# Decoder layer on eight cores: self-attention queries, keys and logits as fp32 products, diagonal by GpSimd products, x added on TensorE, all loads on SyncE's queue

**Profiler page.** How to read it: one execution, slowest core, us unless ns; L and a number is a source line. 1 busy time by engine, 2 the same in 40 slices (tenths; PEclk the granted TensorE clock), 3 DMA queues, 4 the chain that set the end, 5 groups by cost and what they waited for, 6 DMA issues and landing times.

```text
span 177.1 us, 3825 instructions; the slowest of 8 cores (172.8 to 177.1 us)
## 1 busy us (share of the span) xinstructions
PE 154.5 (87%) x1113; PEld 137.1 (77%) x1113; DVE 119.7 (68%) x331; ACT 95.0 (54%) x266; POOL 22.2 (13%) x33
## 2 busy tenths in 40 slices
PE   6269975386959997999999999999999999999874
PEld 6159653174849985888999999999999999999533
DVE  0151789956383696778987897688878778964532
ACT  3033623442306466578668766865966786675001
POOL 3025003400188800000000000000000000000020
PEclk9999999758576996999999999999999999999999
DMA  3889965000000000000000000000000000000000
GB/s 91 236 280 302 314 187 149 6 4 0 2 0 2 0 4 0 0 0 4 4 0 4 0 0 0 4 2 0 6 0 0 4 2 0 4 0 0 0 0 19
DMA packets 6849, 7.20 MB, mean 41 GB/s; under 512 B 749, under 2 KB 5934, under 8 KB 6830
## 3 DMA queue, kind: packets, MB, share of 16 engines
q1 hardware_dynamic: 6686, 6.44, 12.1%
q10 hardware_dynamic: 144, 0.52, 1.0%
HBM read 6.89 MB, written 0.07 MB: 39 GB/s over the span
## 4 chain that ended last, share of the span: by engine, by line
PE 76%; DVE 10%; issue 6%; DMA 4%; POOL 1%; ACT 1%; DVEq 1%; POOLq 0%; ACTq 0%
PE ps_zy L567 18%; PE ps_t L557 13%; PE ps_s L544 8%; PE ps_s L545 7%; PE ps_s L548 7%; DMA x_in<-in_x 4%; PE ps_s L567 3%; DVE xn L876 2%; PE ps_t L400 2%; PE ps_zy L524 2%; PE ps_s L471 2%; PE ps_zy L593 2%; DVE e_pick L922 2%; POOL rstd L285 1%; PE ps_s L360 1%
## 5 line engine op out<-in xcount | busy, mean ns | idle before, releaser
L808 ACT ACTIVATE pt_hi<-ps_t 128x512 fp32r<-128x512 f32 x64 | 33.1, 517 | 27.3 <-PE ps_t L557 26.7
L1017 DVE TENSOR_REDUCE mx<-ps_s 128x1 f32<-128x288 f32 (+1 forms) x64 | 35.6, 572 | 16.2 <-PE ps_s L548 16.2
L1045 DVE TENSOR_TENSOR pt_lo<-ps_t,pt_hi 128x512 fp32r<-128x512 f32 x64 | 36.1, 580 | 3.6 <-ACT pt_hi L808 3.4
L797 ACT ACTIVATE probs<-ps_s,ebias 128x512 f32<-128x512 f32 (+1 forms) x64 | 37.7, 593 | 0.2 <-DVE ebias L1036 0.2
L557 PE MATMUL ps_t<-ident,probs 128*128 128x128 f32 (+1 forms) x208 | 33.8, 276 | 0.7 <-DVE pt_lo L1045 0.7
L557 PEld LDWEIGHTS ps_t<-ident,probs 128*128 128x128 f32 (+1 forms) x208 | 25.3, 142 | 3.8 <-issue 1.3
L544 PE MATMUL ps_s<-ctx_hi,qf_hi 128*128 128x288 f32 (+1 forms) x64 | 27.2, 425 | 0.7 <-ACT probs L797 0.5
L567 PE MATMUL ps_zy<-pt_hi,keys_hi 128*128 128x256 f32 (+1 forms) x91 | 26.3, 289 | 0.0
L567 PE MATMUL ps_zy<-pt_lo,keys_hi 128*128 128x256 f32 (+1 forms) x91 | 26.1, 287 | 0.0
L567 PE MATMUL ps_zy<-pt_hi,keys_lo 128*128 128x256 f32 (+1 forms) x91 | 25.6, 282 | 0.0
L545 PE MATMUL ps_s<-ctx_lo,qf_hi 128*128 128x288 f32 (+1 forms) x64 | 22.9, 359 | 0.0
(11 more groups left out here) (176 smaller groups left out, 225.3 us busy)
## 6 DMA issues: line engine op xcount, KB each, us to landing
ctx_raw<-in_ctx_t SPq DMA_DIRECT2D x1, 800.5 KB, 10.0
keys_raw<-in_ctx_k SPq DMA_DIRECT2D x1, 768.0 KB
w_pq<-in_pq ACTq DMA_DIRECT2D x1, 512.0 KB, 5.4
w_pk<-in_pk SPq DMA_DIRECT2D x1, 512.0 KB, 8.2
w_pv<-in_pv SPq DMA_DIRECT2D x1, 512.0 KB, 9.1
w_wq<-in_wq SPq DMA_DIRECT2D x1, 512.0 KB, 11.2
w_po<-in_po SPq DMA_DIRECT2D x1, 512.0 KB, 13.4
w_wv<-in_wv_t SPq DMA_DIRECT2D x1, 512.0 KB, 14.0
```

The lines of the kernel that those rows point to most:

```text
L797: act.activation(probs[:, u % 2, CUTS[c]:CUTS[c + 1]], ps_s[:, c, 0:w], ACT.Exp, bias=ebias[:, u:u + 1], scale=TEMP, accum_out=sums[:, u, ...
L808: act.activation(hi, src, ACT.Copy).then_inc(pthi_done, 1)
L1017: return dve.tensor_reduce(mx[:, u, c:c + 1], ps_s[:, c, 0:chunk_width(c)], AX.X, ALU.max)
L1045: dve.tensor_tensor(lo, src, hi.bitcast(F32), ALU.subtract).then_inc(ptlo_done, 1)
```

**Old kernel.**

| what | us |
|---|---|
| median of 3 runs (lowest, highest) | 177.26 (177.24, 177.48) |
| the profiled execution's own time | 178.71 |
| its span on the slowest core (core 7), others | 177.1 (172.8 to 175.7) |
| busy on core 7: TensorE products, VectorE, ScalarE, GpSimd | 154.5, 119.7, 95.0, 22.2 |
| x read in by SyncE's queue | 1.07 to 7.98 |
| first query product of the self-attention | 12.15 |
| last product of the self-attention's projection ends | 45.97 |
| turned, normalised rows on TensorE (L601) begin | 52.19 |

**Task.**

```python
def _L0_attn_ref(x, P_q, P_k, P_v, P_o):
    Q = jnp.einsum('bmd,hdk->bhmk', x, P_q)
    K = jnp.einsum('bmd,hdk->bhmk', x, P_k)
    V = jnp.einsum('bmd,hdv->bhmv', x, P_v)
    logits = jnp.einsum('bhmk,bhnk->bhmn', Q, K) * math.sqrt(D_K)
    logits = jnp.where(causal[None, None], logits, -jnp.inf)
    key_weights = jax.nn.softmax(logits, axis=-1)
    o = jnp.einsum('bhmm,bhmv->bhmv', key_weights, V)
    y = jnp.einsum('bhmv,hdv->bmd', o, P_o)
...
x = x + _L0_attn_ref(_layernorm(x), ...)                       # 16 heads of 64, d = 128
x = x + _L0_xattn_ref(_layernorm(x), ctx_1024, ctx_1024, ...)  # 1601 context rows
x = x + _L0_ffn_ref(_layernorm(x), ...)                        # gated, 384 hidden
```

**Modification.** Queries, keys and logits of the self-attention become single fp32 products, so that no parts and rests are made. The key weights are used as they are loaded, the queries are kept by ScalarE (`keep_q`) and the keys by VectorE (`keep_k`). The exponentials are written back into their PSUM bank, and only their row sums are used. The diagonal logit is worked out apart: GpSimd multiplies queries and keys of the own rows, a product with a two-column matrix of ones adds them up by head, VectorE adds the negated maximum, and ScalarE takes the exponential of 8 heads at once. Values are weighed four or two heads at a time. The residual's x enters the projection's PSUM bank as a product with the identity matrix, and the layer norm reads that bank; the copy `x1` is made behind it. `w_pq` is loaded by SyncE's queue behind x, no longer by ScalarE's. GpSimd splits the context in four pieces and begins `keys_lo` only when the normalised rows are done. The batches of `stay_warm` are shorter.

```diff
-        WARM, LEAD_WARM, LOGIT_WARM, VALUE_WARM, TURN_WARM = 36, 8, 16, 12, 24
+        WARM, LEAD_WARM, VALUE_WARM, TURN_WARM = 32, 6, 10, 12
+        DIAG = ps_s[:, 0, 0:H], ps_s[:, 2, 2 * P:2 * P + H]
@@ SyncE, ScalarE: loads
             load(x_got, x_in[:, :, :], x.rearrange("(t p) d -> p t d", p=P))
+            load(pq_got, w_pq[:, :], pq)
             load(pk_got, w_pk[:, :], pk)
...
-            act.dma_start(w_pq[:, :], pq).then_inc(pq_got, 16)
@@ GpSimd
-            pool.wait_ge(pkhi_done, 2)
-            pool.tensor_tensor(pk_lo[:, HV // 2:HV], w_pk[:, HV // 2:HV], pk_hi[:, HV // 2:HV].bitcast(F32),
-                               ALU.subtract).then_inc(pklo_pool, 1)
...
+            def own_products(k):
+                half = slice(k * NP // 2, (k + 1) * NP // 2)
+                pool.wait_ge(qs_done, k + 1)
+                pool.wait_ge(ks_done, 2 * k + 2)
+                pool.tensor_tensor(qk_prod[:, half, :], qs[:, half, :], ks[:, half, 0:P], ALU.mult).then_inc(prod_done, 1)
+                pool.wait_ge(prod_done, k + 1)
...
+            own_products(0)
+            pool.wait_ge(ctxhi_done, 1)
+            context_rest(0)
+            context_rest(1)
+            own_products(1)
+            context_rest(2)
+            context_rest(3)
             inverse_root(1)
 
+            pool.wait_ge(xn_done, 1)
             for k, (rows, tiles) in enumerate(((P, slice(0, FT)), (KL, slice(FT, KT)))):
@@ TensorE
-                    pe.matmul(dst, pk_hi[:, cols], xs_hi, start=True, stop=False)
-                    pe.matmul(dst, pk_hi[:, cols], xs_lo, start=False, stop=False)
-                    mm = pe.matmul(dst, pk_lo[:, cols], xs_hi, start=False, stop=True)
+                    mm = pe.matmul(dst, w_pk[:, cols], xt0[:, :], start=True, stop=True)
...
-                    for q, k, last in ((qs_hi, ks_hi, False), (qs_hi, ks_lo, False), (qs_lo, ks_hi, j == 1)):
-                        for a in range(2):
-                            rows = slice(a * DK, (a + 1) * DK)
-                            mm = pe.matmul(banks[:, a, j, :], q[rows, p, :], k[rows, p, :], start=False, stop=last)
+                    for a in range(2):
+                        rows = slice(a * DK, (a + 1) * DK)
+                        mm = pe.matmul(banks[:, a, j, :], qs[rows, p, :], ks[rows, p, :], start=False, stop=(j == 1))
...
+            def diagonal(k):
+                pe.wait_ge(ones_done, 1)
+                pe.wait_ge(prod_done, k + 1)
+                for p in range(k * NP // 2, (k + 1) * NP // 2):
+                    mm = pe.matmul(DIAG[k][:, 2 * p:2 * p + 2], qk_prod[:, p, :], head_ones[:, :], start=True, stop=True)
+                mm.then_inc(diag_mm, 1)
...
+            pe.wait_ge(gap_done, 2)
+            pe.matmul(Y_SELF, ident[:, :], x_in[:, 0, :], start=True, stop=False)
             for c in range(4):
                 project_self(c)
@@ ScalarE
             def exp_self(g, i):
                 act.wait_ge(nmax_done, 2 * g + i // 2 + 1)
-                if g > 0:
-                    act.wait_ge(picked, 4 * (g - 1) + i + 1)
-                act.activation(e_self[i], logit_bank(g)[:, i // 2, i % 2, :], ACT.Exp, bias=nmx[:, 4 * g + i:4 * g + i + 1],
+                logit = logit_bank(g)[:, i // 2, i % 2, :]
+                act.activation(logit, logit, ACT.Exp, bias=nmx[:, 4 * g + i:4 * g + i + 1],
                                accum_out=sums_s[:, 4 * g + i:4 * g + i + 1]).then_inc(es_done, 1)
 
+            def exp_diagonal(k):
+                heads = slice(k * H // 2, (k + 1) * H // 2)
+                act.wait_ge(gap_done, k + 1)
+                act.activation(e_diag[:, heads], gap[:, heads], ACT.Exp).then_inc(ediag_done, 1)
...
+            for g in range(GROUPS - 1):
                 for i in range(4):
                     exp_self(g, i)
+            exp_diagonal(0)
+            for i in range(2):
+                exp_self(GROUPS - 1, i)
+            exp_diagonal(1)
+            for i in range(2, 4):
+                exp_self(GROUPS - 1, i)
@@ VectorE
-            def pick_own(h):
-                dve.wait_ge(es_done, h + 1)
...
-                dve.scalar_tensor_tensor(out=e_pick[:, h % 2, :], in0=e_self[h % 4][:, 0:P], scalar=1.0,
-                                         in1=ident[:, :], op0=ALU.mult, op1=ALU.mult,
-                                         accum_out=e_diag[:, h:h + 1]).then_inc(picked, 1)
...
-            weigh_values(range(4, 8))
+            diagonal_gap(0)
+            weights(slice(0, 8))
+            weigh_values(slice(0, 4))
+            weigh_values(slice(4, 8))
             copy_turned(1, 0, 2)
             copy_turned(2, 2, 4)
-            weigh_values(range(8, 12))
+            diagonal_gap(1)
+            weights(slice(8, 12))
+            weigh_values(slice(8, 12))
             copy_turned(3, 4, 6)
...
             dve.wait_ge(ys_mm, 1)
-            dve.tensor_tensor(x1[:, :], Y_SELF, x_in[:, 0, :], ALU.add).then_inc(x1_done, 1)
-            dve.wait_ge(x1_done, 1)
-            normalise(1, [x1[:, :]], [xn1[:, :]], xn_done)
+            normalise(1, [Y_SELF], [xn1[:, :]], xn_done)
+            dve.tensor_copy(x1[:, :], Y_SELF).then_inc(x1_done, 1)
```

More of the change, by code:

```diff
@@ L93, in decoder_layer @@
         xn0, xn1, xn2 = sb("xn0", [P, 2, D]), sb("xn1", [P, D]), sb("xn2", [P, D])
-        xt0, xt1, xt2 = sb("xt0", [P, P]), sb("xt1", [P, P]), sb("xt2", [P, P])
+        xt0, xt1, xt2 = sb("xt0", [P, SQ]), sb("xt1", [P, P]), sb("xt2", [P, P])
         stats, mv, var, rstd = sb("stats", [P, 2, 6]), sb("mv", [P, 2, 2]), sb("var", [P, 2]), sb("rstd", [P, 2])
@@ L100, in decoder_layer @@
         xb = sb("xb", [P, D])
-        e_diag, e_pick = sb("e_diag", [P, H]), sb("e_pick", [P, 2, P])
+        gap, e_diag, w_diag = sb("gap", [P, H]), sb("e_diag", [P, H]), sb("w_diag", [P, H])
+        head_ones = sb("head_ones", [P, 2])
+        qs = sb("qs", [P, NP, P])
         q_c = sb("q_c", [P, NP, P])
@@ L115, in decoder_layer @@
         h_gate, h_act = sb("h_gate", [P, HT, P]), sb("h_act", [P, HT, P])
[L118 to L129, removed]
+        ks = w_vo[:, :, :].rearrange("p h d -> p (h d)").rearrange("p (c n) -> p c n", n=SQ)
+        qk_prod = probs[:, 1, 0:HV].rearrange("p (c n) -> p c n", c=NP)
         o_self = probs[:, 0, 0:HV]
         o_self_t = probs[:, 1, 0:HV].rearrange("p (c n) -> p c n", c=NP)
-        e_self = [probs[:, i // 2, HV + i % 2 * SQ:HV + (i % 2 + 1) * SQ] for i in range(4)]
         ps_s = pb("ps_s", [P, 4, 512])
@@ L147, in decoder_layer @@
         mask_done = sem("mask_done")
-        pad_done, bk_done, bv_done = sem("pad_done"), sem("bk_done"), sem("bv_done")
+        ones_done, pad_done, bk_done, bv_done = sem("ones_done"), sem("pad_done"), sem("bk_done"), sem("bv_done")
         ctxhi_done, ctx_split, keyshi_done, keys_split = (sem(n) for n in ("ctxhi_done", "ctx_split", "keyshi_done",
@@ L155, in decoder_layer @@
         xn_done, xt_mm, xt_cp = sem("xn_done"), sem("xt_mm"), sem("xt_cp")
[L156 to L160, removed]
+        qs_mm, ks_mm, qs_done, ks_done = sem("qs_mm"), sem("ks_mm"), sem("qs_done"), sem("ks_done")
+        xt0_act, prod_done, diag_mm = sem("xt0_act"), sem("prod_done"), sem("diag_mm")
+        gap_done, ediag_done = sem("gap_done"), sem("ediag_done")
+        logit_mm, nmax_done, es_done = sem("logit_mm"), sem("nmax_done"), sem("es_done")
         vs_mm, os_done, ot_mm, ot_cp, ys_mm, x1_done = (sem(n) for n in ("vs_mm", "os_done", "ot_mm", "ot_cp", "ys_mm",
@@ L294, in _ @@
             pool.wait_ge(identb_done, 1)
+            then(pool.memset(head_ones[:, :], 0.0))
+            then(pool.memset(head_ones[0:DK, 0:1], 1.0))
+            pool.memset(head_ones[DK:P, 1:2], 1.0).then_inc(ones_done, 1)
+            pool.wait_ge(ones_done, 1)
             then(pool.memset(bk_heads[:, :, :], 0.0))
@@ L299, in _ @@
             inverse_root(0, 2)
-            pool.wait_ge(pkhi_done, 2)
-            pool.tensor_tensor(pk_lo[:, HV // 2:HV], w_pk[:, HV // 2:HV], pk_hi[:, HV // 2:HV].bitcast(F32),
-                               ALU.subtract).then_inc(pklo_pool, 1)
-            pool.wait_ge(pklo_pool, 1)
             pool.wait_ge(mask_got, 16)
@@ L316, in _, with context_rest @@
             pool.wait_ge(bk_done, 1)
-            pool.wait_ge(ctxhi_done, 1)
-            for k, cols in enumerate((slice(0, 2 * BANK), slice(2 * BANK, SKP))):
+            def own_products(k):
[4 more added lines that the diff above has]
+                pool.wait_ge(prod_done, k + 1)
+            def context_rest(k):
+                cols = slice(CUTS[k], CUTS[k + 1] if k < CH - 1 else SKP)
                 pool.tensor_tensor(ctx_lo[:, cols], ctx_raw[:, cols], ctx_hi[:, cols].bitcast(F32),
@@ L415, in logits, with masks @@
                 banks = logit_bank(g)
-                for a in range(2):
-                    mask_logits(banks[:, a])
                 for j in range(2):
                     p = 2 * g + j
```

(152 more changed lines are left out.)

**Outcome.** The edit saved 7.7% of the run time.

| what | before | changed |
|---|---|---|
| median, us (lowest to highest) | 177.37 (177.24 to 179.28, 4 runs) | 164.81 (162.6 to 165.1, 4 runs) |
| ratio, 95% interval | | 0.9227 (0.9109 to 0.9345) |
| the profiled execution's own time | 178.71 | 165.1 |
| its span on the slowest core, others | 177.1 (from 172.8) | 163.3 (from 157.8) |
| busy on the slowest core: TensorE products, VectorE, ScalarE, GpSimd | 154.5, 119.7, 95.0, 22.2 | 150.2, 107.1, 91.7, 24.0 |

The account below looks back on a forecast made before the run. The prediction took a chain of hand-overs, with no engine full, to bound the first 52 us before the loop. Its terms: 177.3 - 3.5 (x) - 7 (self-attention) - 2.8 (normalised rows) = 164 us, range 159 to 169.

Parts of the forecast that it names:

- its largest term: Self-attention, first query product to projection's end: picks, their wait, rests and most small weighings go, 7 us gained.
- x comes earlier: Kernel start: x alone in front lands near 4.4 us, first query product starts near 8.5, 3.5 us gained.
- The picks' wait goes: Self-attention: exponentials' 7.4 us of waiting for picks goes; with VectorE's and ScalarE's lighter work, 7 us taken.
- TensorE's work and the keys hardly change: Self-attention: four fp32 products take about the 0.91 us of 12 rounded ones, the keys likewise; no gain counted.
- The normalised rows are parted from `keys_lo`: Behind the projection: the new wait parts the 3.61 us step from GpSimd's `keys_lo`; 2.8 us of 3.3 gained.
- half a microsecond for TensorE's fold and small products: Behind the projection: TensorE must still finish its fold and 12 small products, so 2.8 us of 3.3 taken.
- The loop keeps its pace: Cross-attention loop: same instructions and pace, it only starts earlier; no gain counted.
- The strongest way to the other side: Before the loop: fp32 products at lower clock, diagonal's detour eats picks' wait, x no earlier; near 179 us; slower 0.02.

**Why the prediction was right, and where its steps were not.**

The time was 164.81 us against 164 forecast, inside the range of 159 to 169. The main cause of the gain is that self-attention's work was taken off VectorE's full queue and that the layer norm behind it is no longer held by GpSimd: with the picks put back on VectorE the kernel took 169.23 us, with the layer norm reading SBUF beside GpSimd's `keys_lo` again 169.33 us, 4.4 and 4.5 us more. The earlier x is the third part. By stages, on the median core, the changed kernel gained 3.4 us up to the first query product, 6.1 us in the rest of the self-attention, 3.9 us between the projection and the turn of the normalised rows, and 1.0 us in the rest.

That the sum came within 1 us is partly luck: its largest term rests on a wrong reason, and the terms that were too small (3.9 us in place of 2.8, and 1.0 in the loop that was counted as nothing) made up for the one that was too large and for a slow core.

- **x comes earlier: 3.5 us forecast, 3.4 measured.** Right. x landed at about 3.7 us, earlier than the 4.4 I estimated (no row gave that figure), and the queries then waited for `w_pq`, which now stands behind it, so that not all of this reached them: they started at 7.47 us on the median core. With `w_pq` loaded on the other queue again they started at 11.18 us and the loop 4.1 us later. Of that only 1.5 us showed in the time of that run (166.34 us): its loop ran at a granted clock of 1.00 and took 121.7 us in place of 123.0, and its slowest core lay 0.9 us above the median core, where the changed kernel's lay 3.3.
- **The picks' wait goes: 7 us forecast, 6.1 measured for the stage. The size was near, the reason was wrong, so the nearness is luck.** I took it that no engine was full before the loop, and took ScalarE's 7.4 us of waiting for the picks as the price. But VectorE was busy 14.0 of the 16 us from 18 to 34 us in the kernel before. With fourteen buffers in place of four in that kernel, the wait was gone, and the time did not move (ratio 0.9993, 0.9943 to 1.0042). The price was VectorE's own work, in order, 3.2 to 4.0 us busy in every 4 us: sixteen picks among it, two of them stretched from 0.28 to 1.33 and 1.48 us by GpSimd. With the picks back in the changed kernel the stretch from the first exponential to the end of the projection took 25.2 us, as before the change (24.7), in place of 20.6. The step that failed is reading an idle time's releaser as a wait that can be taken away, when the releaser itself was full.
- **TensorE's work and the keys hardly change: no gain counted.** A group's logits took 1.06 us as four fp32 products and 0.91 as twelve fp32r products, as expected. But 2.0 us were gained between the first query product and the first exponential (8.65 us before, 6.67 after). Rests and roundings of the split products on VectorE and ScalarE stood there. That they are the 2.0 us is argued and not shown: with the picks back this stretch took 6.45 us, with the other order of loads 6.62, and no run put the split products back alone.
- **The normalised rows are parted from `keys_lo`: 2.8 us forecast, 3.9 measured.** The hold was real: 3.6 us from SBUF beside GpSimd, 0.41 us from PSUM. I credited the new wait, but with the wait alone taken out again the kernel took 162.38 us and the step 0.41 us beside `keys_lo`: reading PSUM is enough. The wait alone, put into the kernel before, was enough too, with 0.35 us. The other 0.7 us: in that run the rows were ready 2.85 us behind the projection, in the changed kernel 2.16. 0.39 us of it is the addition of x, which VectorE no longer makes ahead of the statistics; the rest is a shorter step from the statistics to mean and variance (0.40 us in place of 0.76), whose cause no run shows. I also held back half a microsecond for TensorE's fold and small products; at the clock of 1.00 that core 7 had there they took 1.16 and 0.84 us and ended before the rows were ready. On core 5, at 0.50, they ended later, and the turn came after 3.19 us in place of 2.31.
- **The loop keeps its pace: nearly.** It holds the same instructions, but the rest behind the turn took 121.7 to 123.2 us on the eight cores where it had taken 123.5 to 126.3, with fewer stretches at the lower granted clock. Against that, the slowest core lies 3.3 us above the median core in the changed kernel's profile and lay 2.4 us above it before. So the median span fell by 14.7 us and the slowest span by 13.8; the medians of the times lie 12.6 apart.
- **The strongest way to the other side that I named** had the fp32 products at the lower clock throughout. It did come for part of one core: core 5, at a granted clock of 0.87 from 12 to 34 us, needed 29.9 us from the first query product to the end of the projection, the median core 27.3. That made it the slowest core, 163.3 us with the next at 160.7, and so cost that execution 2.6 us. In two more of the four executions one core alone stood near 163 us; in the fourth the slowest was at 160.9 and the time 162.6.

What stays open: how much of the 6.1 us in the self-attention is TensorE's clock. On core 7 a fold of weights and four projections behind it took 2.08 and 2.05 us at 0.50 before, 1.16 and 1.06 us at 1.00 after, and no run holds the clock fixed. The cores bound it. From the first exponential to the end of the projection, seven cores of the changed kernel took 20.58 us at 2.4 GHz, and core 5, with 3.5 us of it at 1.2 GHz, 21.80: 0.35 us more for each us at the lower clock. With the picks back the median core had 5.4 us at 1.2 GHz. An estimate from these two is that the clock is 1.9 us of the 4.6 that the picks cost there, and VectorE's queue the rest. The lower clock came back with the picks on all eight cores, so it counts among what the picks cost.

**What to carry to other kernels.**

An engine that waits for another's results is not slowed by the wait if the other engine is full: look at the releaser's own busy time first, and take work from it rather than giving the waiter more buffers. Where a short VectorE step on the path reads SBUF just when GpSimd starts a long instruction, let it read PSUM if the data is there, or let GpSimd start behind it. In the kernel before, taking a hold of 3.3 us away by one line brought about 4 us on the median core: 2.1 ahead of the cross-attention, since TensorE's own work then set its start on most cores, and 1.9 in the loop, which then ran at 2.4 GHz. Compare stages by their start and end on all cores: with the load of `w_pq` moved back, the end showed only 1.5 us of a shift of 4 us.

**What the runs showed of the hardware.**

A VectorE step on a 128x128 tile with its data in SBUF was held until the end of the GpSimd instruction that ran beside it: 3.6 us in place of 0.35 us for the normalised rows (one tensor in, both in SBUF), 1.33 and 1.48 us in place of 0.28 us for the picks (two tensors in). The same step with its tensor in PSUM took 0.41 us with or without GpSimd beside it. The Trainium skill says of this, in GPSIMD Engine Reference, "8. Key points", that GpSimd shares its SBUF interfaces with VectorE and contends with VectorE's instructions in a 2-port performance mode or with two SBUF inputs. The traces agree for two inputs; for the normalised rows, with one, they show the hold but not the mode. They add that the normalised rows ended 0.08 us and the picks 0.15 us behind GpSimd's instruction, on every core, so the price was what was left of that instruction and not a share of the bandwidth. Not every step in SBUF is held: the maximum over three columns took 0.146 us beside GpSimd as without it.

The granted clock of the cross-attention's start went with what came before it. In the kernel before, TensorE stood idle for 1.6 to 3.7 us ahead of the turn; all eight cores ran 3 to 7 us of the next 8 at 1.2 GHz (on core 7 the first 5 us at 0.69), and the rest took 123.5 to 126.3 us. With that idle time cut to at most 0.5 us by one line, at most 0.1 us of those 8 ran at 1.2 GHz, and the rest took 122.0 or 122.1 us on all cores. Idle time just ahead is not the only way to it: with the picks back, three cores that had none still ran 5 us of the 8 at 1.2 GHz, after being at that level since before the end of the projection.
